# A graph network on one core: VectorE takes over all low parts of the node update and of the late weights, two weight splits move to the first gathers, and each branch arm holds the rest of the program

## The chip, the core and the metric

The kernel runs on 1 core of one Trainium2 chip. The metric is the device time of one launch in microseconds, here written us, as a median of several runs. Engines are called PE (TensorE, matrix products), DVE (VectorE), ACT (ScalarE), POOL (GpSimd) and SP (SyncE, which here only issues transfers).

## What is computed

The reference is two graph layers over 1250 nodes and 20000 edges, with 512 features, in float32. Cut to what matters:

```
h   = relu(layernorm(x))                                       # nodes
e   = mish(concat(h[src], h[dst], edge_attr) @ W1 + b1)        # 20000 edges
msg = mish(e @ W2 + b2)
agg = segment_sum(msg, dst)                                    # back to nodes
u   = mish(concat(h, agg) @ W3 + b3)
x   = x + layernorm(h + u @ W4 + b4) * gamma + beta
h   = relu(layernorm(x))
out = x + layernorm(h @ Wself.T + mean_of_neighbours(h) @ Wneigh.T + bias) * gamma1 + beta1
```

## The kernel before

Each float32 operand of a large product is split into a high part `hi` (rounded to the type that PE takes at full rate) and a low part `lo = x - hi`. `three_pass` then multiplies hi by hi, hi by lo and lo by hi (lines L374 to L376). Who makes the parts, and when, is what the change is about.

The program has four stages, and every engine works through its own list of instructions in the order in which it is written. Semaphores tie the lists together.

1. **Prologue.** Groups of two tiles of 128 nodes are normalised, turned and multiplied by W1a and W1b. The results go to the tables `tab_a` and `tab_b` in DRAM. The product with W3a (`p_product`) needs nothing from the edges and is kept in `keep`. When the tables are stored, POOL issues the first eight indirect gathers (`gather_a` L562, `gather_b` L573, which adds its rows to those of `gather_a`), then clears the rest of `adjT` (L595) and all of `aggT` (L597), in which two of the three turned input buffers lie.
2. **Edges.** 79 pairs of tiles of 128 edges. For pair p, PE makes z1 from gathered rows (L1442 to L1446), then z2 in two parts (L1463, which needs only `h1_hi`, and L1468, which needs `h1_lo`). It sums messages per window of nodes (L1484) and counts adjacency (L1505). ACT makes the four passes of each mish. DVE has the rest: `cap1` L970, `h1_low` L1001, `tail1` L983, `h1_high` L994, `z2_bias` L1010, `tail2` L1017, `add` L1048. The loop is software-pipelined over three pairs. The last steps are written out; between them stand `split_w(4)` and `split_w(5)`, the high parts of W3b and W4 (L861). POOL makes their low parts (L545) when its last gather is issued.
3. **Node update** (`nodes2`, five groups g of 256 nodes). DVE rounds `aggT` to `g_hi` (L1186), POOL makes `g_lo` (L620), PE multiplies by W3b (`z3_product`), DVE adds `keep` (L1193) and caps (L1199), ACT makes four mish passes, DVE ends it (L1204), ACT makes `u_hi` (L792), POOL makes `u_lo` (L625), and PE multiplies by W4. DVE then adds the rows and normalises (L1252 to L1278), ACT makes `h2o`, PE turns it (L1595) and multiplies by Ws and Wn. z3 runs one group ahead of the product with W4, and the products with Ws and Wn one group behind. POOL also adds b4 and beta0 to the rows (`rows`, L632 and L633), and makes the low parts of Ws and Wn (weights 6 and 7).
4. **Neighbours** (`nodes4`). PE multiplies the dense adjacency by y; DVE normalises and writes out.

The edges have two versions. The one taken is chosen by a value in memory (`span_max`): if the windows are narrow, `edges(True)` and `nodes4(True)` run, otherwise `edges(False)`, `every_adjacency` and `nodes4(False)`. With these inputs the first arm runs. DVE and PE each have one `If` around the edges and one around stage 4, and stage 3 stands between them. At the end of the first arm of the first `If` a jump leads over the second arm.

Of the kernel before, what the change touches and what calls it, by code (L numbers as in the profile page):

```python
# [29 lines left out]
F32 = mybir.dt.float32  # L30
# [4 lines left out]
ALU = mybir.AluOpType  # L35
# [5 lines left out]
C = D // P  # L41
# [3 lines left out]
NT = -(-N_NODES // P)  # L45
NP = NT * P
# [7 lines left out]
GW = 2 * P  # L54
# [18 lines left out]
def build(nc, x, src_t, dst_t, ends_t, dst_r, ea_t, ident_d, ident_h, iota_d, iota_kd, w, v, out):  # L73
# [15 lines left out]
    with ctx:  # L89
# [256 lines left out]
        N_CONST = 16 * (4 + 2 + 1 + C + 2 + 2 + 1)  # L346
        BY_DVE = 3

# [10 lines left out]
        def split_done(eng, k):  # L359

            k = W_ORDER.index(k) if isinstance(k, str) else k
            if k < BY_DVE:
                eng.wait_ge(s_wlo_dve, k + 1)
            else:
                eng.wait_ge(s_wlo, k + 1 - BY_DVE)

        def apart(eng):


            eng.sem_inc(s_apart, 1)  # L370
# [167 lines left out]
        def _(pool):  # L538
# [13 lines left out]
            def ends_of(k, c):  # L552

                pool.tensor_copy(idx_ab[c // 2 % 2][:], ends_i[:, bass.ds(4 * k + c, 2), :]).then_inc(s_idx, 1)
# [25 lines left out]
            ends_of(0, 0)  # L580
            ends_of(0, 2)
            for j in range(2):
                pool.wait_ge(s_tabh[j], 16 * NG)
                pool.wait_ge(s_taba[j], 16 * NG)
                pool.wait_ge(s_tabb[j], 16 * NG)
# [6 lines left out]

            pool.wait_ge(s_w1c, 2)
            pool.wait_ge(s_ix, 5)
            pool.memset(adjT[:, 0:2, :].bitcast(F32), 0.0).then_inc(s_zadj, 1)  # L595
            pool.wait_ge(s_pps, NG)
            pool.memset(aggT[:], 0.0).then_inc(s_zero, 1)  # L597

# [13 lines left out]

            split_w(4)
            split_w(5)
            pool.wait_ge(s_edge_done, 1)

            def agg_low(g):
                pool.wait_ge(s_ghi, g + 1)
                apart(pool)
                pool.tensor_tensor(g_lo[:], aggT[:, 0:C, bass.ds(g * GW, GW)], g_hi[:].bitcast(F32),  # L620
                                   ALU.subtract).then_inc(s_gs, 1)

            def u_low(g):
                pool.wait_ge(s_uhi, g + 1)
                pool.tensor_tensor(u_lo[:].rearrange("p c e -> p (c e)"), r3[:].rearrange("p a b -> p (a b)"),  # L625
                                   u_hi[:].rearrange("p c e -> p (c e)").bitcast(F32),
                                   ALU.subtract).then_inc(s_us, 1)

# [5 lines left out]

            agg_low(0)
            agg_low(1)
            pool.wait_ge(s_vec, 64)
            rows(0)
            split_w(6)
            u_low(0)  # L640
            split_w(7)
            for g in range(2, NG):
                agg_low(g)
                u_low(g - 1)
                rows(g - 1)
            u_low(NG - 1)
            rows(NG - 1)

# [207 lines left out]
        def _(dve):  # L856
# [163 lines left out]
            def edges(sorted_tiles):  # L1020
# [96 lines left out]
                for c in range(3):  # L1117
                    if c == 2:
                        dve.wait_ge(s_zero, 1)
                    step(0, c, begun=c)  # L1120
# [5 lines left out]

                split_w(4)
                step(mm, 2, ea=False)
                split_w(5)
                step(mm, 3, ea=False)  # L1130
# [39 lines left out]
            ea_split(0, 1)  # L1170
            widest = dve.value_load(span_max[:], min_val=0, max_val=NP)
            with dve.If(widest < W):
                edges(True)
                dve.wait_ge(s_adj, PAIRS)
            with dve.Else():
                edges(False)
                every_adjacency()
            dve.memset(z3[:, 0, 0:1], 0.0).then_inc(s_edge_done, 1)


            dve.wait_ge(s_edge_done, 1)

            def agg_high(g):

                since(dve, s_z3p, g)
                dve.tensor_copy(g_hi[:], aggT[:, 0:C, bass.ds(g * GW, GW)]).then_inc(s_ghi, 1)  # L1186

            def z3_in(g):
# [12 lines left out]
            def u_out(g):  # L1201

                dve.wait_ge(s_x3, g + 1)
                dve.scalar_tensor_tensor(r3[:], r3[:], 1.0, z3[:], ALU.subtract, ALU.mult).then_inc(s_u, 1)  # L1204

            def h2_low(g):
# [31 lines left out]
            def nodes2(g, ahead, behind):  # L1238
                if ahead:
                    z3_in(g + 1)  # L1240
                if ahead == 2:
                    agg_high(g + 2)
                if behind:
                    h2_low(g - 1)
                else:
                    dve.wait_ge(s_vec, 64)
# [11 lines left out]
                for j in range(2):  # L1258
                    dve.wait_ge(s_mv2, 4 * g + j + 1)
                    dve.scalar_tensor_tensor(ht[j][:], ht[j][:], mv2[:, j, 0:1], vec["gamma0"][:],  # L1260
                                             ALU.subtract, ALU.mult).then_inc(s_t2, 1)
                for j in range(2):
                    n = 2 * g + j
                    dve.wait_ge(s_rstd2, 4 * g + j + 1)
                    dve.wait_ge(s_xb, n + 1)
                    dve.wait_ge(s_t2, n + 1)
                    if n >= 4:
                        dve.wait_ge(s_h2, n - 3)
                        dve.wait_ge(s_x1st[n % 4], 16 * (n // 4 if n % 4 < 2 else 1))
                    dve.scalar_tensor_tensor(x1t[n % 4][:], ht[j][:], rs2[:, j, 1:2], xt[j][:],  # L1270
                                             ALU.mult, ALU.add).then_inc(s_x1r, 1)
                    dve.wait_ge(s_x1r, n + 1)
                    moments(j, x1t[n % 4][:], 4 * g + 2 + j)
# [9 lines left out]

            agg_high(0)
            split_w(6)
            agg_high(1)
            z3_in(0)
            u_out(0)

            split_w(7)  # L1290
            one_ahead_static(nodes2)
            h2_low(NG - 1)
            y_low(NG - 1)
            q_out(NG - 1)

            def nodes4(exact):
# [10 lines left out]
                for i0 in range(0, NT, 2):  # L1307
# [28 lines left out]
                    for j in range(2):  # L1336
# [7 lines left out]
                                                 ALU.mult, ALU.add).then_inc(s_res, 1)  # L1344

            with dve.If(widest < W):
                nodes4(True)
            with dve.Else():
                nodes4(False)


        @block.tensor
        def _(pe):
# [218 lines left out]

            pe.wait_ge(s_flag, 1)
            widest = pe.value_load(span_max[:], min_val=0, max_val=NP)
            with pe.If(widest < W):
                edges(True)
            with pe.Else():
                edges(False)
                every_adjacency()
            pe.sem_inc(s_pe_edge, 1)  # L1580


            split_done(pe, "W3b")
            def z3_product(g):
# [39 lines left out]

            z3_product(0)
            one_ahead_static(nodes2)
            h2_turned(NG - 1)
            y_product(NG - 1)
            q_product(NG - 1)

            def nodes4(exact):
                pe.wait_ge(s_y, NT)
                pe.wait_ge(s_ylo, NT - 2)
                for i in range(NT):
# [18 lines left out]
                    mm.then_inc(s_nps, 1)  # L1653

            with pe.If(widest < W):
                nodes4(True)
            with pe.Else():
                nodes4(False)

# [47 lines left out]
```

## Time and profile before

| | |
|---|---|
| median of 3 runs (range) | 1110.73 us (1110.45 to 1114.32) |
| time of the profiled execution | 1107.36 us |
| its span, first to last instruction | 1105.5 us |
| busy: PE, DVE, ACT, POOL | 94%, 82%, 67%, 51% of the span |
| prologue | until about 109 us |
| edges | about 109 to 888 us |
| node update | about 891 to 1040 us |
| neighbours | about 1040 to 1103 us |

Times inside the program are counted in us from the start of the span. A row of the timeline gives the start, the duration, the engine, the line, the operation with the tiles that it writes and reads, and how many instructions are merged into it. In brackets stands how long the engine was idle just before it and what ended that idle time. "issue" there means that no other engine's work ended the wait. The shares in the table are means over stages with different limits; which wait ends last must be read in each stage.

### The profile page before, as it was taken

Reading aid. Unit: us, or ns where it says so; the run is one execution under the profiler, and the core shown is the slowest. Engines: PE = TensorE matmul, PEld = TensorE weight load, DVE = VectorE, ACT = ScalarE, POOL = GpSimd, SP = SyncE. Lnnn points to the kernel's source line nnn. Section 1 sums busy time; section 2 is a strip of 40 time slices with the busy share of each in tenths; the row PEclk is TensorE's granted clock in tenths of the full one; section 3 lists DMA queues with packets and bytes.
Section 4 is the critical chain, followed back from the end, with each engine's and each line's share of the span. In section 5 each row is a group of like instructions: output and inputs, shape, how many; then the busy total and the mean of one; then the engine's idle time right before and its main releaser. Section 6 shows DMA issues by size and latency. Waiting matters only on the chain. (4 is left out here: it accounts for less than half of the span.)

```text
span 1105.5 us, 19159 instructions
## 1 busy us (share of the span) xinstructions
PE 1035.9 (94%) x6042; PEld 907.0 (82%) x6042; DVE 908.1 (82%) x1634; ACT 735.9 (67%) x818; POOL 569.1 (51%) x409
## 2 busy tenths in 40 slices
PE   5999799999999999999999999999998666998997
PEld 4779688888888888888888888888887555887785
DVE  5442699999999999999999999999999628777355
ACT  1322588888888888888888888888886513452321
POOL 0304666666666666666666666666665046532110
PEclk9999899999999999999999999999999768999998
DMA  8555566666666665666666666666663171311143
GB/s 272 195 181 136 118 137 132 135 135 128 132 134 129 133 135 125 133 131 134 130 135 135 130 131 130 131 133 133 132 128 88 38 176 47 113 58 39 31 136 101
DMA packets 83553, 138.94 MB, mean 126 GB/s; under 512 B 25074, under 2 KB 36034, under 8 KB 83522
## 3 DMA queue, kind: packets, MB, share of 16 engines
q0 software_dynamic: 35392, 88.04, 38.9%
q1 hardware_dynamic: 48130, 50.51, 15.0%
q8 instruction: 18, 0.29, 0.1%
q14 instruction: 13, 0.11, 0.0%
HBM read 122.84 MB, written 15.66 MB: 125 GB/s over the span
## 5 line engine op out<-in xcount | busy, mean ns | idle before, releaser
L573 POOL DMA_INDIRECT ga<-tab_b,idx_ab x158 | 260.3, 1648 | 154.7 <-DMA ga<-tab_a,idx_ab 127.2
L562 POOL DMA_INDIRECT ga<-tab_a,idx_ab x158 | 202.9, 1284 | 164.4 <-issue 90.2
L1463 PE MATMUL psum<-w_hi,h_hi 128*128 128x512 f32 x632 | 255.0, 403 | 0.0
L1463 PE MATMUL psum<-w_lo,h_hi 128*128 128x512 f32 x632 | 248.2, 393 | 0.0
L1484 PEld LDWEIGHTS psum<-onehot,r 128*128 128x128 f32 x1264 | 158.3, 197 | 13.2 <-DVE r L1017 4.3
L1468 PE MATMUL psum<-w_hi,h_lo 128*128 128x512 f32 x632 | 158.7, 394 | 6.5 <-DVE h_lo L1001 6.5
L1484 PE MATMUL psum<-onehot,r 128*128 128x48 f32 x1264 | 153.8, 276 | 6.4 <-DVE aggT L1048 6.4
L711 ACT ACTIVATE r<-psum 128x1024 f32<-128x1024 f32 x79 | 81.2, 1028 | 102.3 <-PE psum L1446 102.3
L1468 PEld LDWEIGHTS psum<-w_hi,h_lo 128*128 128x128 f32 x632 | 119.8, 190 | 32.3 <-DVE h_lo L1001 7.4
L1463 PEld LDWEIGHTS psum<-w_lo,h_hi 128*128 128x128 f32 x632 | 119.4, 189 | 23.5
L1463 PEld LDWEIGHTS psum<-w_hi,h_hi 128*128 128x128 f32 x632 | 119.2, 189 | 23.4
L1442 PE MATMUL psum<-ea_st,w1c_hi 128*128 128x256 f32 x316 | 122.8, 389 | 3.4 <-DVE h1f L983 3.4
L1446 PE MATMUL psum<-ident,ga 128*128 128x128 f32 x632 | 121.8, 275 | 0.0
L983 DVE SCALAR_TENSOR_TENSOR h1f<-r,psum 128x512 f32<-128x512 f32 x158 | 101.5, 684 | 4.5 <-ACT r L723 2.2
L1017 DVE SCALAR_TENSOR_TENSOR r<-r,zb 128x512 f32<-128x512 f32 x158 | 101.5, 683 | 4.4 <-ACT r L741 4.4
L1001 DVE TENSOR_TENSOR h_lo<-h1f,h_hi 128x1024 fp32r<-128x1024 f32 x79 | 100.6, 1274 | 0.0
L1010 DVE TENSOR_TENSOR zb<-psum,b2b 128x1024 f32<-128x1024 f32 x79 | 96.1, 1217 | 0.0
L1443 PE MATMUL psum<-ea_st,w1c_lo 128*128 128x256 f32 x316 | 90.4, 286 | 0.0
L729 ACT ACTIVATE r<-zb 128x1024 f32<-128x1024 f32 x79 | 83.0, 1050 | 6.7 <-PE psum L1468 5.8
L715 ACT ACTIVATE r<-r 128x1024 f32<-128x1024 f32 x79 | 83.2, 1053 | 6.1 <-DVE r L970 6.1
L741 ACT ACTIVATE r<-r 128x1024 f32<-128x1024 f32 x79 | 83.9, 1061 | 2.5
L719 ACT ACTIVATE r<-r 128x1024 f32<-128x1024 f32 x79 | 83.8, 1061 | 2.5
(137 smaller groups left out, 2072.8 us busy)
## 6 DMA issues: line engine op xcount, KB each, us to landing
ea_raw<-ea_t SPq DMA_DIRECT2D x158, 64.0 KB, 2.9
adj_d<-adjT SPq DMA_DIRECT2D x10, 320.0 KB, 6.0
adj_in<-adj_d SPq DMA_DIRECT2D x10, 320.0 KB, 3.4
xin<-x SPq DMA_DIRECT2D x10, 256.0 KB, 5.1
tab_h<-hout SPq DMA_DIRECT2D x10, 256.0 KB, 4.9
tab_a<-a_sb SPq DMA_DIRECT2D x10, 256.0 KB, 4.4
tab_b<-b_sb SPq DMA_DIRECT2D x10, 256.0 KB, 2.8
xt<-x SPq DMA_DIRECT2D x10, 256.0 KB, 3.1
```

The lines of the kernel that those rows point to most:

```text
L562: pool.indirect_dma_start(out=ga[q][:, j, :], out_offset=None, in_=tab_a, in_offset=bass.IndirectOffsetOnAxis(ap=idx_ab[c // 2 % 2][:, q, ...
L573: pool.indirect_dma_start(out=ga[q][:, j, 0:D], out_offset=None, in_=tab_b, in_offset=bass.IndirectOffsetOnAxis(ap=idx_ab[c // 2 % 2][:, q ...
L983: dve.scalar_tensor_tensor(h1f[:, b, :], r1[:, b, :], 1.0, psum[:, b, :], ALU.subtract, ALU.mult).then_inc(s_h1, 1)
L1001: dve.tensor_tensor(h1_lo[c % 2][:].rearrange("p c e -> p (c e)"), h1f[:].rearrange("p a b -> p (a b)"), h1_hi[c % 2][:].rearrange("p c e ...
L1010: dve.tensor_tensor(zb[q][:], psum[:, 2 + 2 * q:4 + 2 * q, :], b2b[:], ALU.subtract).then_inc(s_zb, 1)
L1017: dve.scalar_tensor_tensor(r2[q][:, j, :], r2[q][:, j, :], 1.0, zb[q][:, j, :], ALU.subtract, ALU.mult).then_inc(s_msg, 1)
L1442: pe.matmul(o, w1c_hi[:, cols], ea_st[q][:], start=True, stop=False)
L1443: pe.matmul(o, w1c_lo[:, cols], ea_st[q][:], start=False, stop=False)
L1446: mm = pe.matmul(oj, ga[q][:, j, cols], ident[:], is_transpose=True, start=False, stop=j == 1)
L1463: pe.matmul(o, h1_hi[q][:, k, j * P:(j + 1) * P], part[slot][:, k, :], start=k + i == 0, stop=False)
L1468: mm = pe.matmul(psum[:, 2 + 2 * q + j, :], h1_lo[q][:, k, j * P:(j + 1) * P], w_hi[slot][:, k, :], start=False, stop=k == C - 1)
L1484: mm = pe.matmul(psum[:, 6, f * W:(f + 1) * W], r2[q][:, j, f * P:(f + 1) * P], onehot[2 * q + j][:, 0:W], start=j == 0, stop=j == 1)
```

## The change

- The high and low parts of W3b and W4 are made by DVE between the last instruction of the prologue (`ea_split(0, 1)`) and the branch. `split_w(4)` and `split_w(5)` leave the edge steps of DVE, and the low parts leave POOL.
- `agg_low` (`g_lo`), `u_low` (`u_lo`) and the low parts of Ws and Wn move from POOL to DVE. POOL keeps only `rows` in the node update.
- POOL clears the first two rows of `adjT` before the gathers, and `aggT` after them in two pieces, the first of which waits for one product less.
- DVE and PE have one `If` for everything: each arm holds its edges, the node update and its last stage.

Core of the diff:

```diff
             ends_of(0, 0)
             ends_of(0, 2)
+
+            pool.wait_ge(s_w1c, 2)
+            pool.wait_ge(s_ix, 5)
+            pool.wait_ge(s_bev, NT - 2)
+            pool.wait_ge(s_h, NT)
+            pool.memset(adjT[:, 0:2, :].bitcast(F32), 0.0).then_inc(s_zadj, 1)
...
-            pool.wait_ge(s_w1c, 2)
-            pool.wait_ge(s_ix, 5)
-            pool.memset(adjT[:, 0:2, :].bitcast(F32), 0.0).then_inc(s_zadj, 1)
+            agg_row = aggT[:].rearrange("p c e -> p (c e)")
+            pool.wait_ge(s_pps, NG - 1)
+            pool.memset(agg_row[:, 2 * C * GW:], 0.0).then_inc(s_zero, 1)
             pool.wait_ge(s_pps, NG)
-            pool.memset(aggT[:], 0.0).then_inc(s_zero, 1)
+            pool.memset(agg_row[:, 0:2 * C * GW], 0.0).then_inc(s_zero, 1)
...
-            split_w(4)
-            split_w(5)
             pool.wait_ge(s_edge_done, 1)
...
-            agg_low(0)
-            agg_low(1)
             pool.wait_ge(s_vec, 64)
-            rows(0)
-            split_w(6)
-            u_low(0)
-            split_w(7)
-            for g in range(2, NG):
-                agg_low(g)
-                u_low(g - 1)
-                rows(g - 1)
-            u_low(NG - 1)
-            rows(NG - 1)
+            for g in range(NG):
+                rows(g)
...
-                split_w(4)
                 step(mm, 2, ea=False)
-                split_w(5)
                 step(mm, 3, ea=False)
...
             ea_split(0, 0)
             ea_split(0, 1)
-            widest = dve.value_load(span_max[:], min_val=0, max_val=NP)
-            with dve.If(widest < W):
-                edges(True)
-                dve.wait_ge(s_adj, PAIRS)
-            with dve.Else():
-                edges(False)
-                every_adjacency()
-            dve.memset(z3[:, 0, 0:1], 0.0).then_inc(s_edge_done, 1)
-
-
-            dve.wait_ge(s_edge_done, 1)
+
+            dve.wait_ge(s_aps, NT)
+            dve.wait_ge(s_bps, NT)
+            for k in (4, 5):
+                split_w(k)
+                low_w(k)
...
+            def agg_low(g):
+                dve.wait_ge(s_ghi, g + 1)
+                dve.tensor_tensor(g_lo[:], aggT[:, 0:C, bass.ds(g * GW, GW)], g_hi[:].bitcast(F32),
+                                  ALU.subtract).then_inc(s_gs, 1)
...
+            def u_low(g):
+                dve.wait_ge(s_uhi, g + 1)
+                dve.tensor_tensor(u_lo[:].rearrange("p c e -> p (c e)"), r3[:].rearrange("p a b -> p (a b)"),
+                                  u_hi[:].rearrange("p c e -> p (c e)").bitcast(F32),
+                                  ALU.subtract).then_inc(s_us, 1)
...
                 if ahead == 2:
                     agg_high(g + 2)
+                    agg_low(g + 2)
...
+                if ahead:
+                    u_low(g + 1)
...
-            agg_high(0)
-            split_w(6)
-            agg_high(1)
-            z3_in(0)
-            u_out(0)
-
-            split_w(7)
-            one_ahead_static(nodes2)
-            h2_low(NG - 1)
-            y_low(NG - 1)
-            q_out(NG - 1)
+            def nodes2_all():
+                agg_high(0)
+                agg_low(0)
+                split_w(6)
+                low_w(6)
+                split_w(7)
+                z3_in(0)
+                agg_high(1)
+                agg_low(1)
+                low_w(7)
+                u_out(0)
+                u_low(0)
+                one_ahead_static(nodes2)
+                h2_low(NG - 1)
+                y_low(NG - 1)
+                q_out(NG - 1)
...
+            def all_edges_added():
+
+                dve.memset(z3[:, 0, 0:1], 0.0).then_inc(s_edge_done, 1)
+                dve.wait_ge(s_edge_done, 1)
+
+            widest = dve.value_load(span_max[:], min_val=0, max_val=NP)
             with dve.If(widest < W):
+                edges(True)
+                dve.wait_ge(s_adj, PAIRS)
+                all_edges_added()
+                nodes2_all()
                 nodes4(True)
             with dve.Else():
+                edges(False)
+                every_adjacency()
+                all_edges_added()
+                nodes2_all()
                 nodes4(False)
```

PE's `If` is changed in the same way. What the change moves in each engine's list is shown below, without times; the names are those of the tiles, with a buffer number behind some.

DVE at the end of the prologue, before. `ea_st` are the edge attributes of pair 1, `span_max` holds the value that chooses the arm, and `keyhot` is the first work of the arm:

```order
L963 CAST ea_st_118<-ea_raw_124 128x256
L965 TENSOR_TENSOR ea_st_118<-ea_raw_124,ea_st_118 64x256
L1171 TENSOR_LOAD span_max
L1171 ISA x2
L1172 COMPARE_AND_BRANCH
L1034 TENSOR_SCALAR keyhot_119<-iota_k,key 128x480
```

and now:

```order
L945 CAST ea_st_118<-ea_raw_124 128x256
L947 TENSOR_TENSOR ea_st_118<-ea_raw_124,ea_st_118 64x256
L843 CAST w_hi_49<-w_raw_57 128x2048
L848 TENSOR_TENSOR w_lo_53<-w_raw_57,w_hi_49 128x2048
L843 CAST w_hi_50<-w_raw_58 128x2048
L848 TENSOR_TENSOR w_lo_54<-w_raw_58,w_hi_50 128x2048
L1345 TENSOR_LOAD span_max
```

Four instructions over 2048 columns, the two parts of W3b and of W4, now stand ahead of the branch.

POOL in the same place, the first gathers and the clearing, as one piece of the difference:

```order
+L587 MEMSET adjT 128x1280
 L562 DMA ga_125<-tab_a,idx_ab_127 128x576 x2
 L562 DMA ga_126<-tab_a,idx_ab_127 128x576 x2
 L573 DMA ga_125<-tab_b,idx_ab_127 128x512 x2
 L573 DMA ga_126<-tab_b,idx_ab_127 128x512 x2
-L595 MEMSET adjT 128x1280
-L597 MEMSET aggT 128x5120
+L601 MEMSET aggT 128x3072
+L603 MEMSET aggT 128x2048
```

The clearing of `adjT` moved ahead of the gathers, and that of `aggT` is cut in two behind them.

DVE where the edges end and the node update begins, before. `z_134` is the mark that all edges are added, `g_hi` and `r` belong to the node update:

```order
L1152 COMPARE_AND_BRANCH
L1175 UNCONDITIONAL_BRANCH
L1178 MEMSET z_134 128x1
L1186 CAST g_hi<-aggT 128x1024
L861 CAST w_hi_51<-w_raw_57 128x2048
L1186 CAST g_hi<-aggT 128x1024
L1193 TENSOR_TENSOR z_134<-keep,psum 128x1024
L1199 TENSOR_SCALAR r_135<-z_134 128x1024
L1204 SCALAR_TENSOR_TENSOR r_135<-r_135,z_134 128x1024
L861 CAST w_hi_52<-w_raw_58 128x2048
```

and now:

```order
L1342 MEMSET z_134 128x1
L1161 CAST g_hi<-aggT 128x1024
L1165 TENSOR_TENSOR g_lo<-aggT,g_hi 128x1024
L843 CAST w_hi_51<-w_raw_57 128x2048
L848 TENSOR_TENSOR w_lo_55<-w_raw_57,w_hi_51 128x2048
L843 CAST w_hi_52<-w_raw_58 128x2048
L1173 TENSOR_TENSOR z_134<-keep,psum 128x1024
L1179 TENSOR_SCALAR r_135<-z_134 128x1024
L1161 CAST g_hi<-aggT 128x1024
L1165 TENSOR_TENSOR g_lo<-aggT,g_hi 128x1024
L848 TENSOR_TENSOR w_lo_56<-w_raw_58,w_hi_52 128x2048
L1184 SCALAR_TENSOR_TENSOR r_135<-r_135,z_134 128x1024
```

The branches that stood between the edges and the mark are gone from here, and the three kinds of low part stand in DVE's own list, each behind its high part. `u_lo` follows right behind these rows, and later once per group ahead of the rows' last step.

## Rows read from the trace of the kernel before

**Rows 1.** Busy time by stretch, node update: engine busy (instructions), clock, DMA.

```profile
890.00:960.00 70.00, 50.77 (x263) 45.35 (x264) 45.42 (x50) 23.37 (x39) 38.84 (x17) 0.82 0.45 124
960.00:1030.00 70.00, 65.34 (x336) 55.77 (x335) 50.33 (x79) 28.93 (x58) 26.65 (x19) 0.98 0.16 54
```

**Rows 2.** Timeline of PE in the last steps of the edges.

```profile
828.64 0.48 PE L1463 MATMUL psum<-w_hi,h_hi 128*128 128x512 f32 x1
...
835.93 0.57 PE L1505 MATMUL psum<-keyhot,ga 128*128 128x480 f16 x2
...
838.09 0.48 PE L1463 MATMUL psum<-w_hi,h_hi 128*128 128x512 f32 x1
...
846.38 3.31 PE L1468 MATMUL psum<-w_hi,h_lo 128*128 128x512 f32 x8 [4.38 <-DVE h_lo L1001]
...
865.14 0.47 PE L1463 MATMUL psum<-w_hi,h_hi 128*128 128x512 f32 x1
...
868.89 1.97 PE L1468 MATMUL psum<-w_hi,h_lo 128*128 128x512 f32 x8
```

**Rows 3.** Timeline of DVE and of POOL in the same place.

```profile
840.76 5.57 DVE L1001 TENSOR_TENSOR h_lo<-h1f,h_hi 128x1024 fp32r<-128x1024 f32 x1
...
840.33 4.92 POOL L545 TENSOR_TENSOR w_lo<-w_raw,w_hi 128x2048 fp32r<-128x2048 f32 x1 [2.11 <-DVE w_hi L861]
```

**Rows 4.** Timeline of DVE and PE, from edges to node update.

```profile
887.43 0.35 DVE L1048 TENSOR_TENSOR aggT<-aggT,psum 128x192 f32 x1 [3.90 <-PE psum L1484]
890.68 0.06 DVE L1178 MEMSET z<- 128x1 f32 x1 [2.90 <-issue]
890.77 0.69 DVE L1186 CAST g_hi<-aggT 128x1024 fp32r<-128x1024 f32 x1
...
894.94 0.55 PE L374 MATMUL psum<-g_hi,w_hi 128*128 128x256 f32 x1 [7.65 <-POOL g_lo L620]
```

**Rows 5.** Timeline of PE, POOL and DVE in the first groups of the update.

```profile
905.65 0.58 PE L374 MATMUL psum<-g_hi,w_hi 128*128 128x256 f32 x1 [3.31 <-POOL g_lo L620]
...
919.86 0.79 PE L374 MATMUL psum<-w_hi,u_hi 128*128 128x512 f32 x1 [5.49 <-POOL u_lo L625]
...
939.60 1.75 PE L1595 MATMUL psum<-ident,h2o 128*128 128x128 f32 x7 [5.49 <-ACT h2o L822]
...
905.55 1.73 POOL L632 TENSOR_TENSOR ht<-ht,vec_b 128x512 f32<-128x512 f32 x1
...
932.38 2.40 POOL L625 TENSOR_TENSOR u_lo<-r,u_hi 128x1024 fp32r<-128x1024 f32 x1 [4.32 <-ACT u_hi L792]
...
932.45 2.88 DVE L1270 SCALAR_TENSOR_TENSOR x1t<-ht,rs,xt 128x512 f32<-128x512 f32 x1
```

**Rows 6.** The page's groups: one pass of a mish on ACT.

```profile
L715 ACT ACTIVATE r<-r 128x1024 f32<-128x1024 f32 x79 | 83.2, 1053 | 6.1 <-DVE r L970 6.1
```

**Rows 7.** Timeline of DVE in the prologue and at the ramp.

```profile
11.07 2.28 DVE L866 TENSOR_TENSOR w_lo<-w_raw,w_hi 128x2048 fp32r<-128x2048 f32 x1
...
96.68 1.31 DVE L1034 TENSOR_SCALAR keyhot<-iota_k,key 128x480 f16<-128x480 f16 x4 [0.60 <-issue]
112.48 1.88 DVE L970 TENSOR_SCALAR r<-r 128x1024 f32<-128x1024 f32 x1 [14.49 <-ACT r L711]
...
141.14 1.21 DVE L1001 TENSOR_TENSOR h_lo<-h1f,h_hi 128x1024 fp32r<-128x1024 f32 x1
```

**Rows 8.** Timeline of POOL at the ramp.

```profile
103.07 1.55 POOL L573 DMA_INDIRECT ga<-tab_b,idx_ab  x1 [0.31 <-issue]
...
109.19 4.62 POOL L597 MEMSET aggT<- 128x5120 f32 x1
...
141.80 1.40 POOL L562 DMA_INDIRECT ga<-tab_a,idx_ab  x1 [0.30 <-issue]
```

**Rows 9.** PE's first z1, and the gathers between 95 and 112 us: issues, median us to landing.

```profile
109.22 0.45 PE L1442 MATMUL psum<-ea_st,w1c_hi 128*128 128x256 f32 x1
...
ga<-tab_b,idx_ab POOLq DMA_INDIRECT x4, 5.6
```

More of the change, by code:

```diff
@@ L346, in build @@
         N_CONST = 16 * (4 + 2 + 1 + C + 2 + 2 + 1)
-        BY_DVE = 3
+        BY_POOL = 3
         def since(eng, s, value):
@@ L361, in split_done @@
             k = W_ORDER.index(k) if isinstance(k, str) else k
-            if k < BY_DVE:
-                eng.wait_ge(s_wlo_dve, k + 1)
+            if k == BY_POOL:
+                eng.wait_ge(s_wlo, 1)
             else:
-                eng.wait_ge(s_wlo, k + 1 - BY_DVE)
+                eng.wait_ge(s_wlo_dve, k + 1 if k < BY_POOL else k)
         def apart(eng):
@@ L611, in _ @@
             step((PAIRS - 3) // 4, 2)
-            split_w(4)
-            split_w(5)
             pool.wait_ge(s_edge_done, 1)
[L617 to L627, printed above, removed]
             def rows(g):
@@ L1118, in edges @@
                     if c == 2:
-                        dve.wait_ge(s_zero, 1)
+                        dve.wait_ge(s_zero, 2)
                     step(0, c, begun=c)
@@ L1571, in every_adjacency @@
                             mm.then_inc(s_wadjp, 1)
[L1573 to L1583, printed above, removed]
             def z3_product(g):
@@ L1623, in nodes2, with nodes2_all @@
                     q_product(g - 1)
[L1625 to L1629, printed above, removed]
+            def nodes2_all():
+                pe.sem_inc(s_pe_edge, 1)
+                split_done(pe, "W3b")
+                z3_product(0)
+                one_ahead_static(nodes2)
+                h2_turned(NG - 1)
+                y_product(NG - 1)
+                q_product(NG - 1)
             def nodes4(exact):
@@ L1653, in nodes4 @@
                     mm.then_inc(s_nps, 1)
+            pe.wait_ge(s_flag, 1)
+            widest = pe.value_load(span_max[:], min_val=0, max_val=NP)
             with pe.If(widest < W):
+                edges(True)
+                nodes2_all()
                 nodes4(True)
             with pe.Else():
+                edges(False)
+                every_adjacency()
+                nodes2_all()
                 nodes4(False)
```

## Prediction

> **What bounds the kernel now.** I read the busy shares by stretch first, then PE's timeline stage by stage, and for each of its gaps the timeline of the engine that ended it. In the edge loop PE starts the high products of one pair after the other every 9.45 us (828.64 to 838.09, L1463) and nothing of this is touched by the change [rows 2]. I take the loop as unchanged. The time that the change can reach lies at four places.
>
> First, the last edge steps. The low products of pair 76 (L1468) begin after 4.38 us of idle PE, released by DVE's `h_lo`, and eight of them take 3.31 us where a later eight take 1.97 [rows 2]. That `h_lo` took 5.57 us, against 1.21 us for the same instruction at the ramp [rows 3, 7]. It began 0.43 us after POOL's 4.92 us `w_lo`, which ended at 845.25; 845.25 + 1.1 is its end, 846.33 [rows 3]. So DVE stood still until POOL was done, and then ran at its usual speed. The low part of W4 does the same one step later.
>
> Second, the join. DVE's last `add` ends at 887.78, and the mark that the edges are done comes at 890.68, after 2.90 us that no other engine explains, where the list has the jump over the other arm [rows 4].
>
> Third, the first groups of the update. PE waits 7.65 us for the first `g_lo`, 3.31 us for the second, 5.49 us for `u_lo` and 5.49 us for the first `h2o` [rows 4, 5]. From 890 to 960 PE is busy 50.8 of 70 us at a clock of 0.82; from 960 to 1030 it is busy 65.3 of 70 at 0.98, so there little can be won [rows 1].
>
> Fourth, the ramp. PE starts the first z1 at 109.22. The second gather that adds rows for pair 0 was issued at 103.07, and such gathers take a median of 5.6 us to land, so 108.7: a slack of about 0.5 us [rows 8, 9]. The first cap on DVE took 1.88 us and ended at 114.36, since POOL was clearing `aggT` until 113.81 [rows 7, 8].
>
> **The change part by part.**
>
> *The edges' end: 10.1 us gained.* Without the splits the loop's rhythm holds to the end. The high products of pair 77 then start at 838.09 + 9.45 = 847.5. The step after has no adjacency and no z1, which take 838.09 - 835.93 = 2.2 us. So pair 78 starts 9.45 - 2.2 = 7.3 us later, and 0.2 more because `h1_hi` is now the last to come: 855.0. From there to its low products it is 868.89 - 865.14 = 3.75 us: 858.8 instead of 868.89. All behind it is the same chain, so 10.1 us. The bounds are 8.7 (PE's wait of 4.4, the slow eight at 1.3, and 3 us for the second split) and 11.
>
> *The join: 2.8 us gained.* The mark now follows the last `add` in the list; 0.1 us is left of the 2.90. If the time was something else than the jump, nothing is gained.
>
> *The node update: 8.5 us gained.* I count from the mark, M (890.68 before). Before, z3 of group 0 starts at M + 4.26, ends at 905.65 - 3.31 = 902.34 and so takes 7.4 us; z3 of group 1 runs from M + 15.0 to 919.86 - 5.49 = 914.37, 8.7 us; the product with W4 starts at M + 29.2 [rows 4, 5]. Now `g_hi` ends at M + 0.78, `g_lo` takes 1.21 on DVE, and z3 starts at M + 2.1 and ends at M + 9.5. Ws and Wn are split in its shadow. Then DVE has the add (1.2), the cap (0.7), `g_hi` (0.7) and `g_lo` (1.2): z3 of group 1 could start at M + 13.4 and end at M + 22.1. `u_lo` is ready before that if nothing is in the way: 9.5 + 1.2 + 0.7 + four passes of 1.06 + 1.2 + 1.1 + 1.2, with 2.3 for a low part between [rows 6, 7]. But POOL now does its four additions of `rows(0)` at this very time, since their vectors were issued just behind the mark. Each takes 1.2 to 1.7 us [rows 5], and DVE's instructions here may stand behind each in turn, as `h_lo` did. With 3.7 us for that W4 starts at M + 25.8, a gain of 3.4. It also follows other products without a gap: 24 of them at the pace of 1.97 for eight are 5.7 us, before about 8.2, so 2.5 more. In DVE's list of each group `u_lo` costs 1.2 us, but the instruction behind it, 2.88 us long and begun 0.07 us after POOL's `u_lo`, falls back to 0.75 [rows 5]: 0.9 gained. Together the first `h2o` comes 6.9 us sooner. In later groups PE is nearly always busy, and I count 0.9 more for the last gap. That is 7.8 with every addition in the way and 11.5 with none; if the clock stays low in W4's product, 5.3. I take 8.5, near the first, since the collision is what the rows show.
>
> *The ramp: 1.8 us lost.* DVE is free at 96.68 - 0.60 = 96.1 [rows 7]. The four instructions take 1.2 + 2.28 + 1.2 + 2.28 = 7.0 us, to 103.2, and DVE then waits for PE anyway, since PE does `p_product` until 109. So on DVE they are free. But POOL issues gathers from 95.8 to 108.3. In the loop a gather that starts at 141.80, while `h_lo` (141.14 to 142.35) runs, ends 0.85 us after `h_lo` does [rows 7, 8]: a gather seems to need DVE's current instruction to end. Put against the four long instructions, the gathers slip by 0.2, 1.2, 0.3 and 1.2 us, and the one that counts is issued at about 105.8 instead of 103.07. It lands at 111.4: z1 starts 2.1 us late. Against this stands that 1.2 us of clearing are gone from behind the gathers. The cap then ends between 115.3 and 116.4, before 114.36 [rows 7]. I take 1.8 lost. The bounds are 0.9 gained (no gather slips) and 4 lost (PE's pause lowers its clock too). With the cover of `p_product` gone, all 7.0 us would show.
>
> The page "SBUF — State Buffer" of the Trainium skill (Who interferes with whom) says that a two-input instruction of DVE holds only the read side of the ports shared with GpSimd, and infers that it does not keep GpSimd from writing descriptors. By that rule only the two casts would hold the gathers; the trace shows a gather held by a two-input `h_lo`.
>
> *Sum:* -10.1 - 2.8 - 8.5 + 1.8 = -19.6 us. The profiled execution took 1107.36 us, so 1087.8. It lies 3.4 us under the median of the runs shown; the differences carry over, so 1110.73 - 19.6 = **1091.1 us**.
>
> **The rivals.**
>
> - *The ramp loses all.* The gathers wait for the whole block of splits, so 7.0 us are lost instead of 1.8: 1096.3. For it: slack is 0.5 us. Against: in the loop gathers pass between DVE's instructions [rows 8].
> - *The gathers do not slip.* They read little and early, and only casts hold them; the ramp gains up to 0.9: 1088.4. The page named above would have it so. Against it is the row at 141.80.
> - *The update gives back.* POOL's additions and a low clock take all but the 2.2 us of the first `g_lo`: 6.3 us less, 1097.4. For it: the clock is 0.82 there [rows 1]. Against: one wait on POOL per group is gone in any case.
> - *Slower.* The new order moves the loops in the instruction lists, and a loop's jump back could cost what the join costs, 2.90 us. The edge loop has 37 passes of two pairs. Seven such stalls (20 us) use up the gain; one in each pass would give 1091 + 107 = 1198. Against: before, a pass shows none, though its jump is of the same kind.
>
> "Runtime: NRT & Kernel Launch" (Instruction fetch mechanics) says that a taken jump whose target is outside the two pages held forces a fetch. The trace agrees at the join with its 2.90 us; the loops' jumps show no such time.
>
> **How the numbers follow.** A measurement of this kernel can tell 0.5%, 5.6 us, from no change. Forecast 0.62; all of the ramp lost 0.11; gathers not slipping 0.10; update gives back 0.11; slower 0.03; several of the losses together, ending within 5.6 us of before, 0.03. The predicted time is the forecast's, 1091. The terms' bounds give 1086 (11, 2.8, 11.5 gained and 0.9 gained would be 1084.5, which is unlikely as a whole) to 1096; the range reaches to 1099 to take in the two loss cases. Faster: 0.94, same 0.03, slower 0.03.
>
> **What the new profile would show.** Right: L1468's counterpart of pair 76 without idle time, `h_lo` never above 1.3 us in the edges; the mark within 0.2 us of the last `add`; z3 of group 0 about 2.1 us after the mark and the product with W4 22 to 26 us after it; the third to sixth gathers ending later than before, and the first z1 at about 111. Wrong: a new gap on DVE or PE labelled "issue" in the edge loop; a first z1 at 116 or later; W4's product still 29 us after the mark.

## The result, and the profile after

| | before | after |
|---|---|---|
| median of 4 runs (range) | 1110.59 us (1109.47 to 1114.32) | 1092.74 us (1092.22 to 1095.94) |
| time of the profiled execution | 1107.36 us | 1092.71 us |
| its span | 1105.5 us | 1090.8 us |
| busy: PE, DVE, ACT, POOL | 94%, 82%, 67%, 51% | 94%, 83%, 67%, 48% |

The ratio of the times is 0.9839, 95% interval [0.9818, 0.986]: 17.9 us less, where 19.6 were forecast. The pair of profiled executions differs by 14.7 us only. What follows reads that pair, front to end.

**Ramp.** The timeline of POOL and then of DVE in the kernel after; a row is start, duration, engine, line, operation with its tiles, and in brackets the idle time before it and what ended it.

```profile
97.72 1.69 POOL L562 DMA_INDIRECT ga<-tab_a,idx_ab  x1 [11.37 <-issue]
99.72 3.15 POOL L562 DMA_INDIRECT ga<-tab_a,idx_ab  x1 [0.30 <-issue]
103.17 2.73 POOL L562 DMA_INDIRECT ga<-tab_a,idx_ab  x1 [0.31 <-issue]
...
109.33 1.55 POOL L573 DMA_INDIRECT ga<-tab_b,idx_ab  x1 [0.30 <-issue]
```

```profile
98.06 1.23 DVE L843 CAST w_hi<-w_raw 128x2048 fp32r<-128x2048 f32 x1
99.32 2.29 DVE L848 TENSOR_TENSOR w_lo<-w_raw,w_hi 128x2048 fp32r<-128x2048 f32 x1
101.53 1.22 DVE L843 CAST w_hi<-w_raw 128x2048 fp32r<-128x2048 f32 x1
102.78 2.29 DVE L848 TENSOR_TENSOR w_lo<-w_raw,w_hi 128x2048 fp32r<-128x2048 f32 x1
...
119.57 0.69 DVE L952 TENSOR_SCALAR r<-r 128x1024 f32<-128x1024 f32 x1 [13.31 <-ACT r L693]
```

The second gather starts beside the first low part and ends at 102.87, only 0.12 us after the second high part: it is held through two instructions of DVE. The third ends at 105.90, 0.83 us after the second low part. The second adding gather is issued 11.6 us after the first gather; before it was 103.07 - 95.80 = 7.3. The first cap ends 22.54 us after the first gather; before, 114.36 - 95.80 = 18.56 [rows 7, 8]. So 4.0 us are lost. The cap takes 0.69 us instead of 1.88, as POOL no longer clears memory beside it.

That saving is used up one step earlier. PE's rows from the z1 products of pair 0, one of before and then three of after:

```profile
110.68 0.36 PE L1442 MATMUL psum<-ea_st,w1c_hi 128*128 128x256 f32 x1
```

```profile
115.17 0.36 PE L1450 MATMUL psum<-ea_st,w1c_hi 128*128 128x256 f32 x1 [3.68 <-DMA ga<-tab_b,idx_ab]
116.42 0.56 PE L1450 MATMUL psum<-ea_st,w1c_hi 128*128 128x256 f32 x1
117.27 0.56 PE L1450 MATMUL psum<-ea_st,w1c_hi 128*128 128x256 f32 x1
```

PE has been idle for 3.68 us, and from 115.6 to 118.5 its granted clock is 0.51 of full speed, the lower of its two levels (1.2 instead of 2.4 GHz); before, it was 1.00 from 109.2 to 111.4. All products of this z1 take 3.30 us instead of 2.16. So the ramp is made of three terms: z1 starts 4.0 us later (17.45 us after the first gather, before 13.42), its products take 1.1 more, and the cap 1.2 less.

**Late edges.** PE's timeline: first a new wait, then the last two pairs.

```profile
833.93 0.38 PE L1450 MATMUL psum<-ea_st,w1c_hi 128*128 128x256 f32 x1 [0.94 <-DMA ga<-tab_b,idx_ab]
...
845.22 0.47 PE L1471 MATMUL psum<-w_hi,h_hi 128*128 128x512 f32 x1
...
848.96 1.98 PE L1476 MATMUL psum<-w_hi,h_lo 128*128 128x512 f32 x8
...
855.06 0.48 PE L1471 MATMUL psum<-w_hi,h_hi 128*128 128x512 f32 x1
...
862.55 0.50 PE L1471 MATMUL psum<-w_hi,h_hi 128*128 128x512 f32 x1
...
866.32 2.00 PE L1476 MATMUL psum<-w_hi,h_lo 128*128 128x512 f32 x8
```

From the high products of pair 76 to the low ones of pair 78 it is 866.32 - 845.22 = 21.1 us, before 868.89 - 838.09 = 30.8 [rows 2]: 9.7 gained, and no low product waits. But PE waits 0.94 us for gathered rows. The next fences are SP's queue after, and the transfers issued from 820 to 835 us (issues, KB each where given, median us to landing), of before and then of after:

```profile
823.12 0.59 SPq L385 DMA_DIRECT2D w_raw<-w_Ws  x1
823.75 0.61 SPq L385 DMA_DIRECT2D w_raw<-w_Wn  x1
```

```profile
ga<-tab_a,idx_ab POOLq DMA_INDIRECT x4, 3.9
ga<-tab_b,idx_ab POOLq DMA_INDIRECT x3, 4.6
```

```profile
w_raw<-w_Ws SPq DMA_DIRECT2D x1, 1024.0 KB, 8.2
w_raw<-w_Wn SPq DMA_DIRECT2D x1, 1024.0 KB, 13.0
...
ga<-tab_b,idx_ab POOLq DMA_INDIRECT x2, 7.6
ga<-tab_a,idx_ab POOLq DMA_INDIRECT x2, 8.6
```

W3b and W4 are split early, so their raw buffers are free early, and SP loads the next two matrices, a megabyte each, beside the last gathers, which then land after a median of 8.6 and 7.6 us instead of 3.9 and 4.6.

**Join.** DVE's timeline from the last add to the next low part, and where POOL comes in:

```profile
884.87 0.35 DVE L1030 TENSOR_TENSOR aggT<-aggT,psum 128x192 f32 x1 [3.90 <-PE psum L1492]
885.29 0.06 DVE L1342 MEMSET z<- 128x1 f32 x1
885.38 0.69 DVE L1161 CAST g_hi<-aggT 128x1024 fp32r<-128x1024 f32 x1
886.11 1.22 DVE L1165 TENSOR_TENSOR g_lo<-aggT,g_hi 128x1024 fp32r<-128x1024 f32 x1
...
896.09 1.50 DVE L1179 TENSOR_SCALAR r<-z 128x1024 f32<-128x1024 f32 x1
897.51 1.75 DVE L1161 CAST g_hi<-aggT 128x1024 fp32r<-128x1024 f32 x1
899.30 2.17 DVE L1165 TENSOR_TENSOR g_lo<-aggT,g_hi 128x1024 fp32r<-128x1024 f32 x1
901.40 3.37 DVE L848 TENSOR_TENSOR w_lo<-w_raw,w_hi 128x2048 fp32r<-128x2048 f32 x1
```

```profile
895.78 1.26 POOL L624 TENSOR_TENSOR ht<-ht,vec_b 128x512 f32<-128x512 f32 x1 [45.88 <-DMA vec_bias<-v_bias]
...
900.36 2.25 POOL L625 TENSOR_TENSOR xt<-xt,vec_beta 128x512 f32<-128x512 f32 x1
```

The mark stands 0.07 us behind the last add, where it was 2.90 [rows 4]. **Update.** The four instructions of DVE beside POOL's four additions (cap, `g_hi`, `g_lo` and a `w_lo`) take 8.8 us, where their likes take 4.9 when alone. PE's answer to both:

```profile
887.48 0.55 PE L374 MATMUL psum<-g_hi,w_hi 128*128 128x256 f32 x1 [2.75 <-DVE g_lo L1165]
...
901.53 0.58 PE L374 MATMUL psum<-g_hi,w_hi 128*128 128x256 f32 x1 [6.73 <-DVE g_lo L1165]
...
910.03 0.40 PE L374 MATMUL psum<-w_hi,u_hi 128*128 128x512 f32 x1
...
926.46 1.97 PE L1592 MATMUL psum<-ident,h2o 128*128 128x128 f32 x8 [5.05 <-ACT h2o L804]
```

From the mark: first z3 at +2.2 (before +4.3), W4's product at +24.7 without a gap (before +29.2), first `h2o` turned at +41.2 (before 939.60 - 890.68 = +48.9) [rows 4, 5].

All together, before to after: the first gather starts at 97.72 instead of 95.80 (+1.9; `e2` and `e3` below, whose prologue is that of before, have 97.04 and 98.01, so this is no effect of the change); first gather to first cap +4.0; loop to pair 76 +1.2; edges' tail -9.7; join -2.8; mark to the first product of stage 4 from 149.1 to 139.7, -9.4; rest +0.1. Sum -14.7.

### The profile page after: what moved, and what is told of

Read it like the earlier page. It is cut to its first block and busy times, and to the rows that moved or that the text cites. A ratio compares the mean times of both kernels' runs of the same rounds, so it can differ in the third digit from the quotient of the medians.

```text
span 1090.8 us, 19153 instructions
## 1 busy us (share of the span) xinstructions
PE 1030.1 (94%) x6042; PEld 901.4 (83%) x6042; DVE 905.5 (83%) x1648; ACT 735.6 (67%) x818; POOL 527.9 (48%) x396
## 5 line engine op out<-in xcount | busy, mean ns | idle before, releaser
L562 POOL DMA_INDIRECT ga<-tab_a,idx_ab x158 | 206.5, 1307 | 122.9 <-PE psum L1454 71.9
L1476 PE MATMUL psum<-w_hi,h_lo 128*128 128x512 f32 x632 | 156.1, 389 | 0.0
L983 DVE TENSOR_TENSOR h_lo<-h1f,h_hi 128x1024 fp32r<-128x1024 f32 x79 | 96.3, 1219 | 0.0
```

Source lines behind the costliest of these rows:

```text
L562: pool.indirect_dma_start(out=ga[q][:, j, :], out_offset=None, in_=tab_a, in_offset=bass.IndirectOffsetOnAxis(ap=idx_ab[c // 2 % 2][:, q, ...
L983: dve.tensor_tensor(h1_lo[c % 2][:].rearrange("p c e -> p (c e)"), h1f[:].rearrange("p a b -> p (a b)"), h1_hi[c % 2][:].rearrange("p c e ...
L1476: mm = pe.matmul(psum[:, 2 + 2 * q + j, :], h1_lo[q][:, k, j * P:(j + 1) * P], w_hi[slot][:, k, :], start=False, stop=k == C - 1)
```

## The experiments

The times of all kernels, with three spans from the profile of each. "Ramp" runs from the first gather to the end of the first cap, "edges" from there to the end of the last add, "update" from the mark to the first product of stage 4. Kernels under one line of before were run together, and the ratio is to that line. The update is much the same in all kernels with the new one (138.7 to 141.2).

| kernel | us | ratio [95%] | ramp | edges | last add to mark | update |
|---|---|---|---|---|---|---|
| before | 1109.97 | | 18.6 | 773.4 | 2.90 | 149.1 |
| e1_splits_only | 1106.00 | 0.9966 [0.9951, 0.998] | 22.9 | 765.0 | 2.93 | 149.9 |
| e2_branch_only | 1107.03 | 0.9974 [0.996, 0.9989] | 18.6 | 772.5 | 0.07 | 150.7 |
| e3_lows_only | 1100.90 | 0.9921 [0.9902, 0.994] | 18.6 | 773.5 | 2.94 | 139.1 |
| e4_after_again | 1091.07 | 0.9836 [0.9821, 0.9851] | 22.6 | 764.0 | 0.07 | 139.7 |
| before | 1109.29 | | | | | |
| e5_splits_first | 1089.11 | 0.9797 [0.9768, 0.9826] | 19.7 | 764.7 | 0.08 | 141.2 |
| e6_splits_in_quarters | 1085.18 | 0.9776 [0.975, 0.9802] | 18.2 | 764.7 | 0.07 | 139.7 |
| e7_late_weight_loads | 1089.05 | 0.9802 [0.9775, 0.9829] | 23.0 | 763.1 | 0.07 | 139.7 |
| e8_rows_late | 1089.31 | 0.9806 [0.9779, 0.9833] | 22.3 | 764.1 | 0.07 | 139.7 |
| before | 1110.54 | | | | | |
| e9_after_third | 1091.64 | 0.9817 [0.979, 0.9845] | 21.9 | 763.8 | 0.07 | 140.7 |
| e10_low_parts_in_quarters | 1087.41 | 0.9791 [0.9768, 0.9815] | 19.2 | 764.8 | 0.07 | 140.5 |
| e11_quarters_and_late_loads | 1083.65 | 0.9765 [0.9741, 0.9789] | 17.9 | 762.8 | 0.07 | 138.7 |
| e12_quarters_first_late_loads | 1084.80 | 0.9769 [0.9744, 0.9794] | 18.0 | 763.3 | 0.08 | 139.9 |

**Each part alone, and the whole again.** `e1_splits_only` is the kernel before with this edit, and POOL no longer makes these two low parts:

```diff
             ea_split(0, 1)
+            for k in (4, 5):
+                split_w(k)
+                low_w(k)
...
-                split_w(4)
                 step(mm, 2, ea=False)
-                split_w(5)
                 step(mm, 3, ea=False)
```

> The kernel before, with one part of the change: both parts of W3b and W4 are made by VectorE ahead of the branch; low parts of the update, clearing and branches stay as before. My theory, from the two traces: the last edge steps gain 9.7 us, the gathers held by the four long instructions cost 4.0 us at the ramp, and the loads of Ws and Wn, which now start while the last gathers run, cost 1.2 to 1.6 us: together 4 to 4.5 us faster than before. Rival 1, the forecast's sizes (10.1 gained, 1.8 lost, no cost of the loads): 8.3 us faster. Rival 2, the gain at the end comes from elsewhere in the change: no faster than before, 4 to 6 us slower.

It took 4.0 us less. The ramp lost 4.3 and the edges gained 8.4. The join kept its stall, in DVE's timeline:

```profile
888.44 0.06 DVE L1181 MEMSET z<- 128x1 f32 x1 [2.93 <-issue]
```

`e2_branch_only` puts update and last stage into each arm of `If` and leaves the rest.

```diff
             with dve.If(widest < W):
                 edges(True)
                 dve.wait_ge(s_adj, PAIRS)
+                all_edges_added()
+                nodes2_all()
+                nodes4(True)
```

> The kernel before, with one part of the change: VectorE and TensorE have one If whose arms hold everything that follows; nothing else moves. My theory: the jump over the second arm at the join costs VectorE 2.8 us, and this comes back in full: 2.8 us faster, the mark of the end within 0.1 us of the last add. Rival 1: the 2.90 us before the mark are the waits and not the jump, so nothing changes. Rival 2, the longer lists cost somewhere else (a stall in the loops or at the end): less than 2.8 us gained, or slower.

2.9 us less, and the row without a wait:

```profile
888.18 0.06 DVE L1338 MEMSET z<- 128x1 f32 x1
```

So the stall at the join belongs to the jump over the other arm and to nothing in the work. `e3_lows_only` moves `agg_low`, `u_low` and the low parts of weights 6 and 7 to DVE:

```diff
             agg_high(0)
+            agg_low(0)
             split_w(6)
+            low_w(6)
...
                     agg_high(g + 2)
+                    agg_low(g + 2)
...
+                if ahead:
+                    u_low(g + 1)
```

> The kernel before, with one part of the change: g_lo, u_lo and the low parts of Ws and Wn on VectorE, only the row additions on GpSimd; W3b and W4 are still split inside the last edge steps with their low parts on GpSimd, and the branches stay. My theory: the node update is 9.4 us shorter, counted from the mark to its last product, and all of it reaches the end: 9 to 9.5 us faster. Rival 1: the update only gained because it followed the edges sooner and with a higher clock; then 5 us or less. Rival 2, VectorE becomes the bound of the update: no gain.

9.1 us less, and the update 10.0 shorter in the profile. `e4_after_again` is the changed kernel, unedited.

> The whole change, unedited, on the same chip as the three parts. If the parts add up, it is faster by their sum, about 4.3 + 2.8 + 9.4 = 16.5 us; the timed runs so far gave 17.9 us. If the parts share a gain (a higher clock where two gaps close together), it is more than the sum by 2 us or above; if they collide, less.

It took 18.9 us less than before, the three parts alone 4.0 + 2.9 + 9.1 = 16.0. The 2.9 us between are within what four intervals of 1.5 to 2 us each leave open, so an interplay of the parts is not shown. The fourth part of the change, POOL's clearing, stands in none of the three and was not tried alone; the ramp of `e1` without it is 22.9 us, and 21.9 to 22.6 in the three profiles of the changed kernel.

**The ramp.** `e5_splits_first` moves the block of splits ahead of the small instructions that make the windows' flags, so that it begins some 3 us ahead of the first gather.

```diff
+            for k in (4, 5):
+                split_w(k)
+                low_w(k)
             dve.wait_ge(s_basein, 32)
```

> The changed kernel with the four split instructions moved up on VectorE by some 30 lines, ahead of the work on the flags, so that they run about 3.7 us sooner against the gathers. My theory: a gather waits for the instruction that VectorE is in, so only the first two gathers still meet a long one: the second adding gather is issued at about 9.3 us after the first gather instead of 11.6 (before: 7.3), and the time is 2 to 2.5 us below the changed kernel, about 20.5 us below before. Rival: the gathers are late for another reason (the clearing of adjT, the stores of the tables), then nothing changes against the changed kernel.

The ramp came down to 19.7. One gather was still held long, for 2.74 us, to 0.85 us behind the last low part. PE was idle for 1.86 us only ahead of the first z1, and its granted clock stayed at 1.00 in it. `e6_splits_in_quarters` makes each part in four instructions of 512 columns.

```diff
-                split_w(k)
-                low_w(k)
+                for c in range(C):
+                    dve.tensor_copy(w_hi[slot][:, c, :], w_raw[k % 2][:, c, :]).then_inc(s_whi, 1)
...
+                for c in range(C):
+                    ins = dve.tensor_tensor(w_lo[slot][:, c, :], w_raw[k % 2][:, c, :],
+                                            w_hi[slot][:, c, :].bitcast(F32), ALU.subtract)
```

> The changed kernel with each of the four split instructions cut into four of 512 columns, in the same place. VectorE's total stays about the same (7.0 to 7.6 us). My theory: each gather waits only for the rest of one instruction of 0.4 to 0.7 us, so the four first gathers lose about 1.5 us together instead of 4.0, and the time is 2 to 2.5 us below the changed kernel. Rival: GpSimd is kept out as long as VectorE has such work, whatever its pieces, then the gathers come as late as in the changed kernel, or later.

The ramp is 18.2 us, all of the 4.0 back, though DVE makes the same parts. The first z1 starts 13.42 us after the first gather, as before, at a granted clock of 1.00. POOL's timeline of this kernel shows gathers about as short as before:

```profile
95.15 1.32 POOL L562 DMA_INDIRECT ga<-tab_a,idx_ab  x1 [11.38 <-issue]
96.78 1.08 POOL L562 DMA_INDIRECT ga<-tab_a,idx_ab  x1 [0.30 <-issue]
```

`e10_low_parts_in_quarters` cuts the low parts only and leaves the high parts whole, to ask which of the two holds a gather.

```diff
                 split_w(k)
-                low_w(k)
+                for c in range(C):
+                    ins = dve.tensor_tensor(w_lo[slot][:, c, :], w_raw[k % 2][:, c, :],
```

> The changed kernel with the two low parts of W3b and W4 made in four instructions of 512 columns each, and the two high parts in one instruction each as before. Theory A (a gather waits at its start for whichever instruction DVE has under way, two-input ones too): the third and fourth gathers no longer end 0.8 us behind a whole low part; the second adding gather begins about 9.5 us after the first gather instead of 11.6, and the first cap ends 19.5 to 20.5 us after it instead of 22.5: 2 to 3 us less than the changed kernel. Theory B (only the one-input high parts hold the gathers, as the page SBUF - State Buffer of the Trainium skill infers): cutting the low parts changes nothing, so 22.5 us from first gather to cap and the same time.

It has theory A's ramp, even a little shorter: 19.2 instead of 21.9 in the changed kernel run beside it. The profiled pair differs by 2.9 us, 2.7 of it in the ramp. The medians are 4.2 us apart, but their intervals overlap. POOL, then DVE:

```profile
98.68 1.14 POOL L562 DMA_INDIRECT ga<-tab_a,idx_ab  x1 [0.30 <-issue]
100.13 1.92 POOL L562 DMA_INDIRECT ga<-tab_a,idx_ab  x1 [0.30 <-issue]
```

```profile
98.29 2.50 DVE L1159 TENSOR_TENSOR w_lo<-w_raw,w_hi 128x512 fp32r<-128x512 f32 x4
100.70 1.22 DVE L843 CAST w_hi<-w_raw 128x2048 fp32r<-128x2048 f32 x1
```

The second gather passes within the cut low part and takes 1.14 us instead of 3.15; the third is held by the whole high part, and ends 0.13 us behind it. So both kinds hold a gather, the two-input one longer because it is longer.

The page "SBUF — State Buffer" of the Trainium skill (Who interferes with whom) has a two-input instruction contend with GpSimd's reads and not with its writes, and infers from this that it does not stop descriptor generation. The rule on reads fits these rows, if a gather reads its indices at its start, which no run here shows. The inference does not hold for an indirect gather: the third one took 1.8 us longer here beside a two-input instruction, and the second passed in 1.14 us once that instruction was cut.

**The loads beside the last gathers.** `e7_late_weight_loads` lets SP wait for the last pair's z1:

```diff
+            sp.wait_ge(s_pre1, PAIRS)
             load_w(6)
             load_w(7)
```

> The changed kernel with the loads of Ws and Wn (1 MB each) held back until the last z1 is done, so that they no longer run beside the last gathers. My theory: the change let these loads start 20 us sooner, they slow the gathers of pairs 77 and 78, and TensorE's waits for gathered rows in the last edge steps (0.9 us and less) are gone: 1.2 to 1.6 us below the changed kernel. Rival: these waits are chance in the gathers, then the time stays; and if Ws or Wn come too late for their split behind the mark, it grows.

SP issues the load of Ws at 852.82 instead of 823.12, PE never waits for gathered rows between 812 and 870, the gathers issued from 818 to 833 us land after a median of 4.0 and 4.6 us, and the edges take 763.1 us. In the eight profiles with early splits and early loads they take 763.8 to 765.0, and PE waits for rows in seven of them, by 0.2 to 1.2 us; in the three with late loads 762.8 to 763.3. The update is not longer for it. The time against before, 0.9802, is not told apart from the changed kernel's, so the gain stands in the profiles alone.

**The collision in the update.** `e8_rows_late` holds POOL's additions until `u_lo` is made:

```diff
             pool.wait_ge(s_vec, 64)
+            pool.wait_ge(s_us, 1)
```

> The changed kernel with GpSimd's first four row additions held back until u_lo of group 0 is made, so that they no longer stand between VectorE's instructions ahead of z3 of group 1. My theory: z3 of group 1 starts 13.5 us after the mark instead of 16.2, W4's product at about 22 instead of 24.7, and 2 to 2.6 us reach the end. Rival: the additions then stand in the way of the group's next step (they are needed when W4's first product is done), and the gain is given back: 0 to 0.5 us.

The second z3 starts 14.0 us after the mark instead of 16.2 and W4's product at +22.6, but the first `h2o` is turned at +40.1, and stage 4 begins at +139.73, as without the edit (139.71). DVE's and PE's rows:

```profile
906.32 1.79 DVE L1162 CAST g_hi<-aggT 128x1024 fp32r<-128x1024 f32 x1
...
921.80 1.97 PE L1593 MATMUL psum<-ident,h2o 128*128 128x128 f32 x8 [6.16 <-ACT h2o L805]
```

So the collision was moved and not taken away: the additions now meet the next `g_hi`, which takes 1.79 us instead of 0.68, and of the 2.1 us that W4's product came sooner, half is gone at the first `h2o`, where PE waits longer. The rest went later. Where PE waits for the last time to turn an `h2o`, `e8` is still 1.5 us ahead (+107.6 against +109.1); in the 20 us behind it PE's granted clock is 0.92, in the changed kernel's profile 1.00. Whether the edit has to do with that is not shown.

**Together.** `e9_after_third` is the changed kernel again, run beside the next kernels and `e10`.

> The changed kernel as it is, so that the three others are compared with it in one call. From the first gather to the end of the first cap it took 22.5 us in its first profile and 22.5 in its second; both theories expect 22 to 23 again, and a time of 0.983 to 0.984 of the kernel before.

`e11_quarters_and_late_loads` has the edits of `e6` and `e7`, `e12_quarters_first_late_loads` also the place of `e5`.

> The changed kernel with high and low parts of W3b and W4 both in quarters, and with SP's loads of Ws and Wn held until the last pair's gathered rows have been used. If the two losses are separate: 18.2 us from the first gather to the end of the first cap instead of 22.5 (-4.3), and no wait of PE for gathered rows from 815 us on (-1.0); together 1092.7 - 5.3 = about 1087.5 where the changed kernel takes 1092.7. If the late loads are only exchanged for a later first Ws product, the time stays at that of the quarters alone, 0.5 to 1 us above this.

> As the kernel above, with the quarters moved ahead of the instructions that make the flags of the windows, so that DVE works on them while POOL still builds the key rows. If the quarters let the gathers pass, the place matters little: from first gather to the end of the first cap 18.2 us, a time within 1 us of the kernel above. If part of the 18.2 us is still owed to the splits beside the first gathers, this falls to 17.5 or less. If the flags are now late, and the branch with them, the ramp is longer than 18.5.

`e11` is the fastest median, 1083.65 us, 8.0 below the changed kernel beside it. In the profiles the ramp gives 4.0 and the edges 1.0, as forecast; 2.7 us more come from a first gather that started sooner and 2.0 from the update, both of code that is the same in the changed kernel (that start lies at 97.7, 97.1 and 97.6 in its three profiles, and at 95.2 and 95.3 in `e6` and `e8` with the same code ahead of it; the update at 139.7, 139.7 and 140.7). The update goes with the granted clock, whose mean over it is 0.93 in `e11` and 0.91 in `e9`; why it differs, and why the first gather's start does, is not shown. `e12` is not told apart from it: with quarters the place of the block no longer matters. The two intervals for `e11` and the changed kernel, [0.9741, 0.9789] and [0.979, 0.9845], do not overlap. Against the quarters alone (`e6`, [0.975, 0.9802]) no gain of `e11` is shown by the times.

## Why the prediction was right, and which term was off

The forecast was 1091.1 us for the median and the time is 1092.7. In the profiled pair it was 19.6 us and 14.7 came.

- *Edges' end, 10.1 forecast, 9.7 measured.* As said: the products of pair 77 start 9.84 after those of 76 (9.45 forecast), of pair 78 another 7.5 (7.5), the low ones 3.77 (3.75). `e1` shows that the splits alone did it.
- *Join, 2.8 and 2.83.* `e2` isolates it: the jump.
- *Update, 8.5 and 9.4.* The collision was there: four instructions were 3.9 us longer, 3.7 counted. That the two are so near is partly luck. Only three of them stand ahead of z3 of group 1, and these were 2.8 us longer; the fourth, a `w_lo`, is not on that path. So W4's product came at +24.7, inside "22 to 26", 4.4 us sooner instead of 3.4. Behind it the sizes held: its 24 products take 5.6 us instead of 8.3 (2.5 counted), and the step to the first `h2o` gained 0.6 (0.9 counted), which makes 7.7 instead of 6.9. Later groups gained 1.7 instead of 0.9. The bound of 11.5 without any collision was not tested: `e8` only moved the first collision, and the update stayed at 139.7.
- *Ramp, 1.8 lost forecast, 4.0 measured.* This is the mis-sized term. That DVE's long instructions hold the gathers was right, and the rival without slips is refuted. But the step "the gathers slip by 0.2, 1.2, 0.3 and 1.2 us" let each gather wait for one instruction only. The second one was held through a low part and the high part behind it, 3.15 us instead of the 0.97 it takes before, and the third for 2.73 instead of 0.95. The slip of the adding gather was 4.3 us, not 2.7, and z1 started 4.0 us late, not 2.1. (It began at 115.17 instead of "about 111"; 1.9 us of that lie in the first gather's own start.) The lower clock of PE, which the forecast put into its bound of 4 alone, did come: +1.1 us. The shorter cap, -1.2, hides it: from the first z1 to the end of the cap it takes 5.09 us, before 5.14. That the loss equals z1's lateness is luck. `e1` has the loss too (4.3).
- *Not foreseen: the two loads.* The working freed the raw buffers of W3b and W4 early and did not ask what SP would load into them. With early loads the edges of the profiles are 0.6 to 2.1 us longer than with late ones; no median shows it.
- The rival with all 7.0 us lost, the one in which the update gives back, and the one with stalls in the loops did not come: the ramp lost 4.0, the update gained 9.4, and from 150 to 815 us the view of waits lists none of PE, before or after, and DVE only short ones for ACT.
- The first gather's start differs by 1.9 us between the profiled executions for no reason in the change. So the pair shows less than the medians, 14.7 against 17.9. Why that start varies, by 3 us over these kernels, is not shown.

## What to carry to other kernels

Work moved to a free stretch of VectorE isn't free if GpSimd is issuing gathers at that time: cut it into short instructions. Here the ramp was then as short as before, with the same work done. A late gather can cost twice: PE's clock was lower behind the longer pause. When a buffer's reader moves forward, look at what the next transfer into it will run beside. And look for a jump on the critical path where two arms of a branch join: copying the rest of the program into both arms bought 2.9 us for no work.

## What the hardware showed that I had not expected

- A gather beside long VectorE instructions is held by both kinds: it ends 0.83 to 0.85 us behind a two-input one and 0.12 us behind a cast, and one that has waited for the first kind can be caught by a cast right behind it (3.15 us for an instruction of 0.97).
- A cast over 2048 columns takes 1.22 us in one instruction and 1.55 in four, a subtraction 2.29 and 2.50. So the cutting costs 0.2 to 0.3 us for each, 1.1 us of DVE for the block, which delayed nothing here.
- Beside two transfers of a megabyte each, gathers took a median of 8.6 and 7.6 us to land, before 3.9 and 4.6; with the transfers held back it was 4.0 and 4.6.
- With 3.68 us of idle PE ahead of the first z1, its products ran at a granted clock of 0.51 and took 3.30 us; with 1.86 us (`e5`) or 0.88 us (`e10`) of it, at 1.00 and 2.1 us.
